# Seven rounds of a software pipeline in one turn of the hardware loop, and a later place for the ranks, in a convolution, attention and expert kernel

**Profiler page.** How to read it: one execution, slowest core, us unless ns; L and a number is a source line. 1 busy time by engine, 2 the same in 40 slices (tenths; PEclk the granted TensorE clock), 3 DMA queues, 4 the chain that set the end, 5 groups by cost and what they waited for, 6 DMA issues and landing times. The chain is left out here.

```text
span 9878.8 us, 151803 instructions
## 1 busy us (share of the span) xinstructions
PE 7028.3 (71%) x44262; PEld 4576.1 (46%) x44262; DVE 6040.6 (61%) x14744; ACT 4946.6 (50%) x9025; POOL 2231.9 (23%) x2197
## 2 busy tenths in 40 slices
PE   4677777777777777777777777777766446666666
PEld 4444444444444444444444444444423336555665
DVE  5666666666667666666666676666655882333333
ACT  5455555545555555555554455555535881233333
POOL 2222222222222222222222222222220112222221
PEclk8777777777778777777787777777767775777775
DMA  5444454444444444444444444444433655588878
GB/s 157 125 119 116 119 121 122 125 129 110 111 121 121 111 113 117 115 124 113 119 126 130 119 110 118 114 118 113 106 81 110 202 177 152 222 313 307 315 308 313
DMA packets 1243729, 1472.45 MB, mean 149 GB/s; under 512 B 494491, under 2 KB 1057438, under 8 KB 1232566
## 3 DMA queue, kind: packets, MB, share of 16 engines
q1 hardware_dynamic: 874518, 938.57, 31.9%
q10 hardware_dynamic: 291056, 318.54, 9.5%
q0 software_dynamic: 77360, 205.60, 9.3%
HBM read 872.39 MB, written 793.38 MB: 169 GB/s over the span
## 5 line engine op out<-in xcount | busy, mean ns | idle before, releaser
L552 ACT ACTIVATE pmem<-pair 128x768 f32<-128x768 f32 x1536 | 1217.9, 814 | 1050.7 <-PE pair L1095 542.4
L872 DVE TENSOR_REDUCE mx<-pair 128x1 f32<-128x768 f32 x1536 | 1419.8, 953 | 456.8 <-PE pair L1065 365.6
L504 ACT ACTIVATE XT<-XT,Bn,A 110x128 f32<-110x128 f32 x3520 | 1502.1, 490 | 109.6 <-issue 83.3
L1065 PE MATMUL pair<-kmem,qmem 96*128 96x384 bf16 x3072 | 1092.4, 454 | 525.1 <-DVE mx L872 317.2
L1095 PE MATMUL pair<-qmem,kmem 99*128 99x384 bf16 x3072 | 905.1, 402 | 432.8 <-ACT pmem L552 336.7
L959 PE MATMUL bank<-WGc,XR 128*110 128x113 f32 x7040 | 1205.2, 275 | 0.0
L648 DVE BATCH_NORM_STATS2 ST<-XT 110x6 f32<-110x128 f32 x3520 | 746.1, 279 | 637.0 <-ACT XT L487 596.8
L959 PEld LDWEIGHTS bank<-WGc,XR 128*110 128x110 f32 x7040 | 1108.2, 192 | 12.6 <-issue 12.6
L958 PE MATMUL bank<-K,XR 128*110 128x128 f32 x3520 | 1031.9, 293 | 77.7 <-DMA XR<-in_x 50.9
L1673 ACT ACTIVATE OT<-bank 128x440 f32<-128x440 f32 x704 | 506.9, 768 | 1001.8 <-PE bank L1785 737.6
L1785 PE MATMUL bank<-K,FT 110*128 110x110 f32 x3520 | 595.8, 334 | 461.3 <-DMA FT<-table 228.8
(11 more groups left out here) (278 smaller groups left out, 11312.7 us busy)
## 6 DMA issues: line engine op xcount, KB each, us to landing
table<-current SPq DMA_DIRECT2D x32, 6050.0 KB, 22.3
FT<-table SPq DMA_DIRECT2D x352, 550.0 KB
out<-OT ACTq DMA_DIRECT2D x352, 550.0 KB
XR<-in_x SPq DMA_DIRECT2D x864, 220.0 KB, 4.0
current<-XT ACTq DMA_DIRECT2D x96, 1210.0 KB
GR<-glog SPq DMA_DIRECT2D x384, 256.0 KB, 6.6
glog<-PG SPq DMA_DIRECT2D x160, 605.0 KB
current<-XT SPq DMA_DIRECT2D x64, 1210.0 KB
```

The costliest lines, as they stand in the source:

```text
L504: ins = a_.activation(XT[:, h, :], XT[:, h, :], ACT.Identity, bias=Bn[:, h:h + 1], scale=A1[:, h:h + 1])
L552: a_.activation(PR[n % 4][:, :, :], halves(PS[n % 2]), ACT.Exp).then_inc(S["exp_done"], 1)
L872: v.tensor_reduce(mx[:, n:n + 1], halves(PS[n % 2]), AX.XY, ALU.max).then_inc(S["max_read"], 1)
L1065: ins = t.matmul(PS[n % 2][:, a, 0:HALF], QS[0:KROWS, h, q * 128:(q + 1) * 128], KS[0:KROWS, h, a * HALF:(a + 1) * HALF], start=True, stop ...
```

**Timings so far.**

| what | value |
|---|---|
| time, median of 3 runs | 9898.67 us (9874.15 to 9950.1) |
| the profiled execution | 9880.33 us, span 9878.8 us |
| mean granted clock | 0.747 |
| PE / DVE / ACT / POOL busy | 71% / 61% / 50% / 23% of the span |
| last ranks of `sel` | begin at 7231.5 us of the span |
| instructions | 151803 |

**Reference program.**

```python
# layer 0, on the channel-normalised x
y = conv(x, conv_w, 7x7 taps, dilation 5)            # one output map
imp = sigmoid(gelu(batch_norm(y)))
xs = x * imp
_, idx = top_k(imp.reshape(B, -1), 768)              # 768 pixels of each image
idx = sort(idx)
tokens = take(xs, idx) + make_pos(H * H, C)[idx]
q, k_, v = split(tokens @ w_qkv.T + b_qkv)           # 8 heads of 16
o = softmax(q @ k_.T / sqrt(16)) @ v
t1 = layernorm(tokens + o @ w_o.T + b_o)
t2 = layernorm(t1 + relu(t1 @ w1.T + b1) @ w2.T + b2)
xf = xf.at[idx].set(t2)                              # put back; x = x + xf
# then, over all pixels of x as tokens: experts that choose their top 8 tokens
logits = ln(t) @ gate_w.T + gate_b                   # 64 experts
vals, idx = top_k(softmax(logits, over tokens), 8)
out = expert_mlp(weighted sum of the 8 tokens of each expert)
t = t + scatter_add(out * vals)
```

**Modification.** The loop body now holds seven rounds, and the loop has 4 turns instead of 28. A `Later` round takes the register products of the first round of its turn and adds constants to them. The ranks of `sel` on PE move from dense slot 18 to 21, the reading of these ranks on DVE from 20 to 22, and the gate logits of the selected tokens from 22 to 25. The gathers and masking transfers on the GpSimd queue stay as they are, one unbroken run.

```diff
+UNROLL = 7
@@
+class Later(Round):
+
+    def __init__(self, first, by):
+        self.first, self.by, self.it = first, by, first.it + by
+
+    def times(self, per):
+        return self.first.times(per) + self.by * per
@@
-            with eng.Fori(4, B) as i:
-                it = Round(eng, i)
-                one(it, *images(4, it))
+            with eng.Fori(0, (B - 4) // UNROLL) as i:
+                first = Round(eng, eng.snap(i * UNROLL + 4))
+                for u in range(UNROLL):
+                    it = Later(first, u)
+                    one(it, *images(4, it))
@@
-        MASK_AT, EQ_AT, CHOOSE_AT, SEL_AT, RANK_AT = 12, 14, 17, 18, 20
+        MASK_AT, EQ_AT, CHOOSE_AT, SEL_AT, RANK_AT = 12, 14, 17, 21, 22
@@
-        TURN1_AT, WO_AT, TURN2_AT, QK_AT, V_AT, TURN3_AT, H_AT, W2_AT, TURN4_AT, LG_AT = 1, 2, 4, 5, 7, 8, 10, 12, 20, 22
+        TURN1_AT, WO_AT, TURN2_AT, QK_AT, V_AT, TURN3_AT, H_AT, W2_AT, TURN4_AT, LG_AT = 1, 2, 4, 5, 7, 8, 10, 12, 20, 25
```

**Effect.** Change in run time: -0.8%.

The changed kernel took 9844.06 us (median of 14 runs), the kernel before 9923.98 us (14 runs): a ratio of 0.992, 95% interval 0.9895 to 0.9945. That is 0.8% faster, about 80 us. The forecast added up 290 us, shaded to a time of 9630 us; the measured time lies above the stated range of 9480 to 9800 us. Two of the 14 runs of the changed kernel fell in a slower state (10022.2 and 21363.69 us) and are left out of the ratio. The profiled executions took 9880.33 us before and 9797.22 us changed.

What follows compares the result with a forecast made beforehand. Chained waits between PE, DVE and ACT were taken to set each token-phase round, with no engine full. Gains of 187 + 50 + 56, about 290 us, were shaded to 9630 us; range 9480 to 9800 us in 8 of 10 cases.

Steps and rivals of the forecast that it cites:

- the three terms: Whole kernel: 187 us from the loop turns, 50 us from PE's clock, 56 us from the ranks; about 290 us.
- the later ranks: Dense stretch: PE does slots 18 and 19 while waiting for DVE; 2 us net in 28 rounds, 56 us.
- The turns of the loop: Loop jump: 24 of 28 go, each freeing 4.8 us before and 3.0 us in DVE's maxima, 187 us.
- The 50 us for the clock: After the loop turn: shorter PE idle leaves a higher clock, about 2 us a round, some 50 us.
- The rival that straight code would stall as often: Loop body: straight code stalls on "issue" just as often, since the same instructions must arrive; slower by over 1%, 0.03.
- the second half of this: Slot 20 turn: still waits for DVE's last normalisation, 3 to 4 us earlier; PE idles just before it instead.
- The other side: Straight code stalls as often and PE's low clock lasts 3 us longer per round; near 9980 us, chance 0.03.

**Why the prediction was wrong.**

**The main cause.** The change gains 6.4 us a round at the end of the round and gives 2.9 us back in the score stretch, the 48 slots of scores and exponentials; over 27 rounds that is 173 us against 78 us, and the whole kernel is 80 us faster. The step that failed is that the sum had no term for the score stretch: it took that stretch as untouched by the change, and did not price the 796 us that ACT and DVE of the kernel before spend there in waits whose end no record explains. They come from 18 indirect transfers (12 gathers of tokens, 6 masking transfers) that POOL issues in one run in each round. While this run goes on, the results of PE reach ACT and DVE late, the last of them about 3 us after its last issue. With these transfers left out of both kernels the change is worth 292 us (9537.4 to 9245.7 us). Leaving them out takes 382 us off the kernel before, 531 us off the kernel with the seven-round loop alone (9761.7 to 9231.0 us) and about 598 us off the changed kernel (9844.1 to 9245.7 us, measured in two batches).

That 292 us are so near to the forecast of 290 is luck. Without the transfers the seven-round loop alone already brings 306 us (9537.4 to 9231.0 us), more than the three terms together, and the later ranks, booked at 56 us, bring nothing.

**The turns of the loop.** The forecast was that 24 of the 28 jumps go and that each frees 4.8 us at the boundary and 3.0 us in the maxima, 187 us. The mechanism was right, and the size nearly: from the last dense matmul to the first matmul of the second pass of scores a round is 6.4 us shorter, 173 us over 27 rounds, and a round that lost its jump is 7.0 us shorter (67.5 to 60.5 us). Without the indirect transfers it is 7.8 us a round (68.8 to 61.0 us), 211 us. (A round of the kernel before takes 230.8 us, not the 226 us that the forecast named.) The 50 us for the clock were booked in this same stretch, so 237 us stand against the 173. PE's own idle of 7 us did not count in full, as forecast, since DVE follows the variance directly now. The packets of the instruction queues fit a fetch: in one turn of the kernel before, between the last dense matmul (4256.1 us) and the first score matmul (4263.4 us), five of them start, the last 5.0 us in. The Trainium skill (Runtime: NRT & Kernel Launch, Instruction fetch mechanics) says that prefetch is sequential and that a taken branch to a page not held stalls the engine; the traces agree, with 7.0 us on "issue" per turn before, and three such waits between 900 and 7000 us in the changed kernel. The rival that straight code would stall as often is refuted.

**What was given back.** The score stretch grew from 79.8 to 82.7 us, and to 81.8 us with the seven-round loop alone, so most of the growth comes with the loop. The run of transfers takes 23.5 to 23.8 us in both kernels and finds PE at the same slot (29.5 of 48), but in the changed kernel the results are late sooner, 7.5 instead of 9.3 us into the run in the median. Two fewer slots are begun when the release comes (41.0 instead of 43.0), and 11.2 us of work are left until the first dense matmul instead of 8.6 us; this difference is nearly the whole growth. With the transfers left out the stretch is 66.0 us against 67.6 us, so straight code as such does not lengthen it. Why the results are late sooner is open: no run moved the transfers alone.

**The later ranks.** The forecast was 2 us net a round, 56 us. They brought nothing: with seven rounds a turn and no indirect transfers the kernel took 9245.7 us with them and 9231.0 us without (two batches, ratios to the kernel before 0.9338 and 0.9342). With the transfers they cost 34 us alone (ratio 1.0037, 1.0005 to 1.0068): the dense stretch is 1.2 us shorter, the score stretch 5.4 us longer. On top of the seven-round loop they go with 66 to 82 us more (9844.1 against 9777.6 and 9761.7 us, separate batches). The wait of some 12 us for `sel` did go, and in the changed kernel PE began dense slot 18 8.2 us earlier within the stretch (57.2 instead of 65.4 us), slot 22 2.6 us earlier, and slot 25 at the same 80.6 us. In one round, this is how the time was waited away again (timeline of the changed kernel):

```profile
3983.13 0.32 PE L971 MATMUL bank<-K,XR 128*110 128x128 f32 x1 [4.97 <-DMA XR<-in_x]
...
3990.96 0.28 DVE L751 TENSOR_TENSOR sel<-ar,gt 110x110 f32<-110x110 f32 x1
...
3992.81 0.46 PE L971 MATMUL bank<-K,XR 128*110 128x128 f32 x1 [7.25 <-DMA XR<-in_x]
...
3995.21 1.49 PE L1017 MATMUL pair<-K,U 128*128 128x128 f32 x6
```

PE stood 4.97 and 7.25 us for x loads, which had cost it little while it was the late one (21.4 us in all before, 275.0 us now). The transposes of slot 20 (3995.21), which wait for DVE's last normalisation, came only 2.0 us earlier (69.4 instead of 71.4 us into the stretch, where 3 to 4 us were forecast). A wait that is moved off PE was no gain, because PE was not the engine that this stretch waits for. The forecast had named the second half of this and still booked 2 us.

**The clock.** 50 us were booked for a higher clock after a shorter idle at the turn. The clock did rise there: over the first 15 us of the maxima the granted clock is 0.57 before and 0.76 in the changed kernel (means of the 27 rounds), and the matmuls of the maxima average 440 ns instead of 454 ns. But the stretch as a whole gave less than was booked without it, so no gain of its own can be seen. In the score stretch the granted clock fell from 0.74 to 0.71 and the matmuls went from 402 to 410 ns, and the clock of the whole run stayed (0.747 and 0.745). Without the transfers it rises from 0.752 to 0.770 with the seven-round loop alone, and the score stretch is 2.1 us shorter; whether the clock is its cause was not tested.

**The other side.** The slower outcome had a chance of 0.03, and the one within 1%, which came, 0.09. The ranks and the give-back in the score stretch both took from the gain, and the chances treated the sum as nearly certain.

**What to carry to other kernels.**

A stall removed at a loop's jump is real and can be read well from the "issue" waits, but it is kept only if nothing later in the round takes it back; look first for a stretch whose end is set by something of fixed length, here a run of 18 indirect transfers from POOL. Waits with an unexplained releaser that two engines end nearly together (ACT and DVE 0.03 us apart in one round before, 0.83 us in the changed kernel) deserve their own line in the sum. Moving a wait off an engine is worth nothing in a stretch that another engine's chain ends, so time such a change alone.

**What the runs showed of the hardware.**

- During a run of 18 indirect transfers issued by POOL (23.5 us, DMA share only 0.14 to 0.15, 39 GB/s) the results of PE reached the other engines up to 15 us late: a matmul recorded at 4149.50 us raised its semaphore at 4164.40 us, and the raises of the matmuls behind it followed within 0.94 us. The first wait of ACT or DVE on it begins in most rounds 4 to 12 us after the first gather, and the last ends, in the median of the rounds of each kernel, 2.6 to 3.0 us after the last issue; in two rounds with the seven-round loop alone it ended 4.1 us before it. Leaving the run out took away all waits on "remote" in the window of 900 to 7000 us and 382 to about 598 us. The Trainium skill (SBUF — State Buffer, Who interferes with whom) says that DMA never contends with a compute engine; the bytes are few here, so it need not be the transfers themselves, but with them left out nothing held PE's results. Which part of issuing or carrying them does it was not tried.
- A jump of the hardware loop cost PE 7.0 us and, shortly after, DVE 3.0 us on "issue" (181.7 us in 26 waits and 70.0 us in 23). With 4 turns instead of 28 PE's waits are 19.4 us in 3 times, and a round without a jump is 7.0 us shorter from the last dense matmul to the second pass of scores (60.5 against 67.5 us).
